# Interleaving the next image's preparation with an image's attention, and copying both transposed halves on ScalarE

**Profiler page.** How to read it: one execution, slowest core, us unless ns; L and a number is a source line. 1 busy time by engine, 2 the same in 40 slices (tenths; PEclk the granted TensorE clock), 3 DMA queues, 4 the chain that set the end, 5 groups by cost and what they waited for, 6 DMA issues and landing times.

```text
span 868.0 us, 17389 instructions
## 1 busy us (share of the span) xinstructions
PE 666.8 (77%) x5028; PEld 503.4 (58%) x5029; DVE 551.5 (64%) x1772; ACT 427.9 (49%) x1231; POOL 243.3 (28%) x411
## 2 busy tenths in 40 slices
PE   2997767699776779978767898776742399999953
PEld 1694344569534346964434597443441399998952
DVE  4435888776498868649787765887964144444434
ACT  1326536433753634356355325733711288787852
POOL 5100040130434001124400211631013355555540
PEclk9998998999999889999988999896985599999985
DMA  9800000000000000001000000100032122222236
GB/s 319 232 1 1 1 4 1 26 24 1 28 23 5 1 25 25 1 17 34 5 1 1 1 25 4 47 7 24 0 114 51 50 65 61 67 65 63 63 108 233
DMA packets 34220, 39.59 MB, mean 46 GB/s; under 512 B 11246, under 2 KB 26720, under 8 KB 33888
## 3 DMA queue, kind: packets, MB, share of 16 engines
q1 hardware_dynamic: 28592, 27.74, 10.6%
q0 software_dynamic: 4416, 9.00, 3.1%
q10 hardware_dynamic: 1152, 2.10, 0.7%
HBM read 25.39 MB, written 14.50 MB: 46 GB/s over the span
## 4 chain that ended last, share of the span: by engine, by line
PE 49%; DVE 26%; issue 9%; DMA 6%; POOL 5%; ACT 4%; SPq 1%; POOLq 1%; DVEq 0%; ACTq 0%
PE ps L1293 7%; PE ps L1506 6%; PE ps L1345 6%; DVE nmx L910 6%; DVE r_P L920 5%; PE ps L1287 4%; PE ps L1312 4%; PE ps L1615 3%; PE ps L1369 3%; PE ps L1599 3%; DMA R<-xs_d 3%; PE ps L1336 3%; ACT r_P L685 2%; POOL xs_d L625 2%; DMA kbdw<-z_d 2%
## 5 line engine op out<-in xcount | busy, mean ns | idle before, releaser
L685 ACT ACTIVATE r_P<-ps,nmx 128x225 f32<-128x225 f32 (+1 forms) x192 | 85.9, 465 | 44.1 <-DVE nmx L910 44.1
L827 ACT ACTIVATE R<-ps,R 128x128 f32<-128x128 f32 x292 | 83.5, 368 | 46.4 <-PE ps L1599 46.3
L1287 PE MATMUL ps<-ident,r_P 128*128 128x128 f32 (+1 forms) x384 | 62.0, 310 | 54.1 <-DVE r_P L920 45.4
L1287 PEld LDWEIGHTS ps<-ident,r_P 128*128 128x128 f32 (+1 forms) x384 | 48.6, 165 | 85.5 <-DVE r_P L920 69.5
L625 POOL DMA_INDIRECT xs_d<-pay,pos x64 | 62.3, 974 | 124.9 <-DVE pos L1090 106.7
L910 DVE TENSOR_REDUCE nmx<-ps 128x4 f32<-128x900 f32 (+1 forms) x64 | 73.5, 1154 | 24.9 <-PE ps L1369 24.9
L659 POOL DMA_INDIRECT z_d<-R x72 | 69.4, 964 | 68.7 <-DVE R L1258 46.0
L1369 PE MATMUL ps<-kbd,qT 64*128 64x450 f32 (+1 forms) x256 | 76.1, 697 | 6.7 <-ACT kbd L802 5.1
L1599 PE MATMUL ps<-R 128*128 128x128 f32 x584 | 79.0, 279 | 0.0
L1615 PE MATMUL ps<-fw_sb,R 128*128 x576 | 77.9, 278 | 0.0
L558 POOL TENSOR_TENSOR rstd<-vpe,minus_half 128x8 f32<-128x8 f32 x8 | 13.3, 1658 | 212.7 <-DVE vpe L885 212.7
(11 more groups left out here) (217 smaller groups left out, 1323.4 us busy)
## 6 DMA issues: line engine op xcount, KB each, us to landing
R<-xs_d SPq DMA_DIRECT2D x76, 65.0 KB, 1.8
kbdw<-z_d SPq DMA_DIRECT2D x8, 512.0 KB, 5.0
x_sb<-x SPq DMA_DIRECT2D x4, 512.0 KB, 3.4
w1k_sb<-w1k SPq DMA_DIRECT2D x1, 2048.0 KB, 10.0
w1v_sb<-w1v SPq DMA_DIRECT2D x1, 2048.0 KB, 14.7
fw_sb<-fw SPq DMA_DIRECT2D x1, 2048.0 KB, 10.5
fw_sb<-fw SPq DMA_DIRECT2D x4, 512.0 KB, 11.0
t_d<-r_P SPq DMA_DIRECT2D x4, 512.0 KB, 2.6
```

Source lines behind the costliest of these rows:

```text
L685: last = sc.activation(Pb[t % NRING][:, h, 0:m], bank(ph, name)[:, (h % 2) * m:(h % 2) * m + m], ACT.Exp, bias=nmx[:, t % NRING, h:h + 1], ...
L827: last = sc.activation(hT[:, r % 2, c, :], hid(r)[:, C * c:C * c + C], ACT.Gelu, bias=wx[:, r, O_B1 + c:O_B1 + c + 1])
L1287: last = tr(bank(ph, name)[0:m, k * j:k * j + k], src, ident[0:k, 0:k])
```

**Starting point.**

| what | value |
|---|---|
| median of 3 runs | 871.69 us (871.59 to 872.61) |
| the profiled execution: its time / its span | 869.9 us / 868.0 us |
| mean granted TensorE clock | 0.902 |
| TensorE matmul busy | 666.8 us (77%) |
| VectorE busy | 551.5 us (64%) |
| ScalarE busy | 427.9 us (49%) |
| GpSimd busy | 243.3 us (28%) |

**Computes.**

```python
q_c, k_c, v_c = qkv(layernorm(xs), qkv_cmp)                 # 1024 tokens, 128 channels, 4 heads
k_cmp = mlp(unfold(k_c) + pos); v_cmp = mlp(unfold(v_c))     # 4x4 blocks at stride 2: 225 keys
attn_cmp = softmax(q_c @ k_cmp.T * SCALE); out_cmp = (attn_cmp @ v_cmp) @ proj_cmp
idx = top_k(attn_cmp.sum(heads).mean(queries), 16)           # blocks for the next branch
k_slc, v_slc = take(blocks(k_s), idx), take(blocks(v_s), idx)        # 256 keys
out_slc = (softmax(q_s @ k_slc.T * SCALE) @ v_slc) @ proj_slc
out_win = window_attention(x, 7x7, bias_table)               # 25 windows of 49 tokens
g = sigmoid(mlp(xs)); t = x + g0*out_cmp + g1*out_slc + g2*out_win
out = t + sum over top 2 experts of w_e * mlp_e(layernorm(t))
```

**Patch.** The two programs of attention and seam become four stages per image (compressed tiles, windows, selected tiles, seam), and parts of the next image's preparation and of the previous image's router are written between the tiles of these stages on every engine. The PSUM banks are planned for the whole program by stage: scores have banks 0 to 3, transposed probabilities 4 and 5, inserted work mostly 6 and 7, and window scores always 0 and 1. Both halves of the transposed probabilities are copied by ScalarE, one tile later than before (`F_LAG`). The queries of the first two branches and the next image's block values also go to ScalarE. Key blocks for two heads instead of four take half the memory; window scores are two products of 64 rows in place of one of 128. The expert weights share the memory of the two layer weights, and are loaded after the last image's value layer.

```diff
-T_LAG = 2
-NRING = T_LAG + 1
+T_LAG = 2
+F_LAG = 3
+NRING = 3
...
-        fw_sb = sb("fw_sb", [128, E, WPK])
+        w1_sb = sb("w1_sb", [128, E * WPK])
+        w1k_sb = w1_sb[:, 0:2 * C * NPOS].rearrange("p (s n) -> p s n", s=NPOS)
+        w1v_sb = w1_sb[:, 2 * C * NPOS:4 * C * NPOS].rearrange("p (s n) -> p s n", s=NPOS)
+        fw_sb = w1_sb[:, :].rearrange("p (e n) -> p e n", e=E)
...
 (ScalarE)
+            def chunks_out(b, s, t, m1):
+                for a, m in enumerate((128, m1)):
+                    name = f"T{s}{t}{'ab'[a]}@{b}"
+                    act.wait_ge(*filled(name))
+                    dst = PT[0:m, a, :, 128 * (t % PSLOT):128 * (t % PSLOT) + 128]
+                    src = bank(name)[0:m, :].rearrange("p (h n) -> p h n", h=HEADS)
+                    if s == "c":
+                        sc.activation(dst, src, ACT.Copy, accum_out=impacc[0:m, a, t:t + 1]).then_inc(read_sem(name), 1)
+                    else:
+                        sc.activation(dst, src, ACT.Copy).then_inc(read_sem(name), 1)
...
+            def compressed_tiles(b):
+                h, prev = b + 1, b - 1
+                for t in range(NT + F_LAG):
+                    if t >= F_LAG:
+                        chunks_out(b, "c", t - F_LAG, M1)
                     if t < NT:
+                        exps(b, "c", t, NB)
+                    if t == 0 and h < B:
+                        for i in range(2):
+                            image_by_tokens(h, i)
...
 (VectorE)
-                def first_chunk(s, t):
-                    name = f"T{s}{t}a"
-                    dve.wait_ge(*filled(ph, name))
...
+            def selected_tiles(b):
+                for t in range(NT + F_LAG):
+                    if t < NT:
+                        maxima(b, "s", t, 256)
+                    if 1 <= t <= NT:
+                        divide(b, "s", t - 1, 256)
+                    if t == O_LAG + 1:
+                        branch_output(b, "s", 0, osT)
+                    if t in (1, 3, 5):
+                        gated_bias(b, t // 2)
...
 (TensorE)
+            def compressed_tiles(b):
+                h, prev = b + 1, b - 1
+                for t in range(NT + F_LAG):
+                    if 0 <= t - T_LAG < NT:
+                        turned_probabilities(b, "c", t - T_LAG, (M0, M1))
+                    if t + 1 < NT:
+                        scores(b, "c", t + 1, NB)
...
+                    if t == 0 and h < B:
+                        image_by_tokens(h)
+                    if t == 1 and prev >= 0:
+                        router_input(prev)
+                    if t == 2:
+                        window_projection(b, "qw", 0, 0)
+                        window_values(b, 0)
...
+                    if t == 6 and h < B:
+                        block_projection(h, "kc", 1)
+                    if t == 7 and h < B:
+                        block_projection(h, "vc", 2)
...
+            def window_stage(b):
+                h = b + 1
+                if h < B:
+                    key_layer(h, range(8))
...
+                    if h < B and g < W_EARLY + 6:
+                        key_layer(h, range(8 + 4 * (g - W_EARLY), 12 + 4 * (g - W_EARLY)))
...
+            def selected_tiles(b):
+                h = b + 1
+                for t in range(NT + F_LAG):
+                    if 0 <= t - T_LAG < NT:
+                        turned_probabilities(b, "s", t - T_LAG, (128, 128))
+                    if t + 1 < NT:
+                        scores(b, "s", t + 1, 256)
+                    if t < NT and h < B:
+                        value_layer(h, range(4 * t, 4 * t + 4))
...
+                    if t == NT and h < B:
+                        gate_hidden(h)
...
+            def seam(b):
+                h = b + 1
+                branch_output(b, "s", 1, (128, 128))
+                if h < B:
+                    first_scores(h)
...
+                for t in range(NT):
+                    branches_by_tokens(b, t)
+                if h < B:
+                    compressed_values_and_gates(h)
+                    slc_queries(h)
+                else:
+                    router_input(b)
+                    router_logits(b)
+                    ranks(b)
```

More of the change, by code:

```diff
@@ L81 @@
 NROW = ROW_BR + E
[L84 to L139, removed]
-    return plan, uses
@@ L143, with psum_plan, put, around @@
[L143 to L152, removed]
+def psum_plan():
+    plan, uses = {}, [0] * 8
+    def put(bank, name):
+        plan[name] = (bank, uses[bank])
+        uses[bank] += 1
+    def around(banks):
+        turn = itertools.cycle(banks)
+        def fill(*names):
+            for name in names:
+                put(next(turn), name)
+        return fill
+    def scores(s, t, b):
+        for k in range(2):
+            put(2 * (t % 2) + k, f"S{s}{t}{'ab'[k]}@{b}")
+    def turned(s, t, b):
+        for k in range(2):
+            put(4 + k, f"T{s}{t}{'ab'[k]}@{b}")
+    every = around(range(8))
+    every(*(f"{n}@0" for n in ("xt0", "xt1", "xh0", "xh1", "kc0", "kc1", "vc0", "vc1", "qc0", "qc1", "gh0", "gh1",
+                               "kw0", "kw1", "kw2")), "pb", "mk@0", "pc", "mv@0", "k2@0", "gv@0", "qs0@0", "qs1@0")
+    scores("c", 0, 0)
+    for b in range(B):
+        h = b + 1
+        extra = around((6, 7))
+        for t in range(NT + F_LAG):
+            if 0 <= t - T_LAG < NT:
+                turned("c", t - T_LAG, b)
+            if t + 1 < NT:
+                scores("c", t + 1, b)
+            extra(*compressed_extras(b, t))
+            if t >= NT + 1:
+                put(0, f"SW{t - NT - 1}@{b}")
+        extra = around((4, 5, 6, 7))
+        if h < B:
+            put(3, f"mk@{h}")
+        extra(f"imp@{b}", f"Oc1@{b}")
+        for g in range(W_EARLY, NGRP + OW_LAG):
+            if g < NGRP:
+                put(0, f"SW{g}@{b}")
+            if g == NGRP + 1:
+                scores("s", 0, b)
+            if 0 <= g - PW_LAG < NGRP:
+                extra(*(f"PW{p}@{b}" for p in pairs_of(g - PW_LAG)))
+            if 0 <= g - OW_LAG < NGRP:
+                extra(f"OW{g - OW_LAG}@{b}")
+            if g == SEL_STEP:
+                put(2, f"sel@{b}")
+        for t in range(NT + F_LAG):
+            if 0 <= t - T_LAG < NT:
+                turned("s", t - T_LAG, b)
+            if t + 1 < NT:
+                scores("s", t + 1, b)
+            if t == 0 and h < B:
+                put(6, f"mv@{h}")
+            if t == T_LAG - 1:
+                put(7, f"vt@{b}")
+            if t == O_LAG + 1:
+                put(7, f"Os0@{b}")
+            if t == NT and h < B:
+                put(0, f"gh0@{h}")
+                put(1, f"gh1@{h}")
+            if t == NT + 1 and h < B:
+                put(7, f"k2@{h}")
+            if t == NT + 2 and h < B:
+                put(2, f"qc0@{h}")
+                put(3, f"qc1@{h}")
+        extra = around((4, 5, 6, 7, 2, 3))
+        extra(f"Os1@{b}")
+        if h < B:
+            scores("c", 0, h)
+            extra(*(f"kw{i}@{h}" for i in range(len(WPARTS))))
+        extra(*(f"pj{t}@{b}" for t in range(NT)))
+        if h < B:
+            extra(f"gv@{h}", f"qs0@{h}", f"qs1@{h}")
+        else:
+            extra(f"tt0@{b}", f"tt1@{b}", f"rt@{b}", f"rk@{b}")
+    return plan, uses
@@ new lines, in hidden_from_bank, with hidden_keys_in_place @@
+            def hidden_from_bank(name, dst, biases):
+                act.wait_ge(*filled(name))
+                for a in range(2):
+                    last = sc.activation(dst[:, a, :], bank(name)[:, NB * a:NB * a + NB], ACT.Gelu, bias=biases[a])
+                last.then_inc(read_sem(name), 1)
+            def hidden_keys_in_place(h):
+                act.wait_ge(*copied(f"mk@{h}"))
+                for a in range(2):
+                    last = sc.activation(hk[:, a, :], hk[:, a, :], ACT.Gelu, bias=b1k[:, a:a + 1])
+                last.then_inc(hk_ready, 1)
@@ new lines, in second_weight, with opening @@
+            def second_weight(b):
+                act.wait_ge(ldif_ready, b + 1)
+                sc.activation(ldif[:, 1, :], ldif[:, 0, :], ACT.Exp).then_inc(lexp_ready, 1)
+            def opening():
+                for i in range(2):
+                    image_by_tokens(0, i)
+                for i in range(2):
+                    pixels(0, i)
+                for i in range(2):
+                    block_keys(0, i)
+                act.wait_ge(bq_ready, 1)
+                for i in range(2):
+                    queries(f"qc{i}@0", qT, i, 0)
+                for i in range(2):
+                    gate_hidden(0, i)
+                window_keys(0, 1)
+                act.wait_ge(*copied("pc"))
+                hidden_from_bank("mk@0", hk, [b1k[:, a:a + 1] for a in range(2)])
+                hidden_from_bank("mv@0", hv, [col(f"b1v{a}") for a in range(2)])
+                key_blocks(0)
+                gate_exp(0)
+                for i in range(2):
+                    queries(f"qs{i}@0", qTs, i, 1)
@@ L745, in seam @@
```

(187 more changed lines are left out.)

1388 lines of the change are left out of this document (701 added, 687 removed).

**Forecast.** TensorE's 126.46 us was taken to bound each 157.10 us period; 8 us of waits made about 134, saving 23 us three times (69). With 6 us from the opening, 871.7 - 69 - 6 gave about 797 us, range 765 to 832.

**After the run.** Change in run time: -3.3%.

| | before | after |
|---|---|---|
| median | 872.14 us (871.59 to 872.61, 4 runs) | 843.39 us (842.62 to 844.91, 4 runs) |
| ratio | 1 | 0.9673 (95% interval 0.9656 to 0.9689) |
| span of the profiled execution | 868.0 us | 841.0 us |
| TensorE / VectorE / ScalarE busy | 666.8 / 551.5 / 427.9 us | 665.6 / 478.1 / 451.7 us |

The kernel became 28.7 us faster, where 75 us were forecast and 765 us was the lower, 832 us the upper end of the range.

A forecast was written before the change was run, and what follows sets the result against it.

The forecast's parts named there:

- The floor of a period is thus TensorE's own 126.46 us: One image's period, 157.10 us before: TensorE's busy time, 126.46 us, is the least it can take.
- Waits between engines that take their work in order should cost another 8 us: In each period, in-order waits between engines add 8 us to TensorE's floor, giving about 134 us, 23 us less.
- The last image has nothing to overlap ... nothing there: Last image and expert stage: with nothing to overlap and the expert stage unchanged, no time is gained or lost.
- The opening loses the window queries and values, about 6 us: Opening, before the first maxima: window queries and values leave it, saving about 6 us.
- The expert stage with its loads stays as it is: Expert stage: it and its loads are unchanged, so no gain was counted there.
- ScalarE's tile then costs ... an estimated 3.9 us: Attention tiles: four exponentials, accumulator reads and two copies take 3.9 us; in selected tiles ScalarE is about as tight as TensorE.
- VectorE and ScalarE per image: Busy time per image: VectorE falls from 115.85 to about 102 us, ScalarE rises from 75.05 to about 85, perhaps 90.
- The way to the other side: Interleaved tiles: ScalarE holds the score banks, a period grows past 157 to some 163 us, total near 885; slower has 0.05.

**Why the prediction was wrong.**

**The measured outcome and its main cause.** The kernel gained 28.7 us (872.14 to 843.39), by emptying three seams from some 63.5 to some 19.7 us each. It did not gain the 75 us that were forecast, because the work that was written between the compressed tiles was not hidden there: those stages grew from 29.8, 29.6, 30.4 and 30.4 us to 48.1, 53.2, 51.1 and 49.7 us, 82 us in all. The cause of half of this growth is the order of ScalarE's program, a ring of waits: ScalarE copies out inserted results, which TensorE produces late in a tile, before it copies out the transposed probabilities, whose banks TensorE needs to begin the next tile. With these two exchanged and nothing else, the kernel took 798.5 us in place of 843.4; the wait of the second image's transposes for ScalarE fell from 8.2 to 0.3 us, and the compressed stages gave back 42.5 us. The other 39.4 us stayed, with TensorE busy for 37.8 of the 40.7 us of the second image's stage: they go with the moved work itself, 17.8 us of TensorE's busy time in that stage, which had 9.6 us free before.

In the terms of the forecast, the 48 us that are missing are 28.6 us in the three periods (a period is the time from one image's first maxima to the next's) and 22.6 us in the last image, less 3.3 us by which the opening did better.

**"The floor of a period is thus TensorE's own 126.46 us": right.** The second image's four stages have 122.8 us of TensorE's busy time after the change (40.90 + 28.71 + 39.02 + 14.17), and 120.6 us with ScalarE's order exchanged.

**"Waits between engines that take their work in order should cost another 8 us": this is the first step that failed.** The mechanism is the one named, but its size was a guess, worked out from no row. The second image's period is 145.1 us long and has 22.3 us in which TensorE does nothing, 12.3 of them in the compressed tiles; with ScalarE's order exchanged it has 11.0. The three periods saved 14.8, 11.2 and 14.5 us, 40.4 us and not 69. With ScalarE's order exchanged they saved 75.8 us (128.1, 131.7 and 131.8 us long, from 154.0, 156.3 and 157.1), a little more than was forecast: the forecast took it for granted that inserted work fills holes, and that is a matter of the order on every engine, not of free time alone.

**"The last image has nothing to overlap ... nothing there": the second step that failed.** The last image has no seam to lose, but its compressed tiles still take in the third image's router and its own window queries and values: TensorE is busy for 37.16 us there in place of 20.77, and the stage grew by 19.3 us. Its selected tiles, which have no value layer to take in, grew by 5.1 us (30.0 to 35.1): VectorE adds the gated bias of the three projections there (24 instructions, 575.3 to 591.8 us, 2.2 us in front of every second tile's maxima), which in the kernel before stood in the third seam (516.6 to 522.9 us). VectorE has next to no idle time between these tiles; that it sets their pace is read from the trace, and no run moved this work back. The windows gained 1.8 us. From its first maxima to the end of its mixing the image grew from 101.3 to 123.9 us, 22.6 us. Moved work has to be booked twice: where it leaves, and where it arrives, also in rounds where nothing leaves. With the better order 13.8 us of this stay (115.1 us). That the run with ScalarE's order exchanged came out at 798.5 us, next to the forecast of 797, is thus in part luck: the periods' surplus of 7 us and an opening 2.4 us better than forecast made up for most of it.

**"The opening loses the window queries and values, about 6 us": right in kind, too small,** it lost 9.3 us. **"The expert stage with its loads stays as it is": right,** 226.4 us before and 226.5 us after, from the last statistics to the end.

**"ScalarE's tile then costs ... an estimated 3.9 us" and may become the limit: too high, and not the limit.** The estimate added the exponentials and the reads of their accumulators, which overlap in the trace: four exponentials with their reads in the second image's fourth compressed tile start at 216.04 and end at 217.85 us, 1.8 us. In the kernel before with both copies on ScalarE and nothing else changed, where ScalarE works with next to no gap, a whole selected tile of four exponentials and two copies took 2.75 us (296.57 to 299.32 us). In the changed kernel's selected tiles ScalarE is busy for 29.5 of 41.1 us and TensorE for 39.0. When the first half of the copies was put back on VectorE, in the order of the changed kernel, the time was 840.4 us, hardly less than 843.4; with the better order it was 807.7 us and so 9 us worse there than on ScalarE. And the kernel before gained 10 us from both copies on ScalarE alone (870.1 to 859.8 us). So the division of the copies, which the change also made, was neither what held the gain back nor a mistake.

**VectorE and ScalarE per image,** forecast at about 102 and 85 to 90 us: 96.1 and 81.1 us in the second image.

**The way to the other side,** interleaved programs that wait for each other at every tile, was near the right mechanism, with the wrong size: ScalarE did hold banks for too long, but those of the transposed probabilities and not of the scores, and by its order and not by its load. This took the 42.5 us that the exchanged order recovered, but no period grew past the old one (139.3, 145.1 and 142.6 us after).

The Trainium skill, page "Perfetto Trace Analysis", section "Optimization Strategy", says that a gap which repeats on the engine that should be full can mean too little SBUF or PSUM for the next tile. A gap before the transposes repeated here, of about 1.4 us, and the banks of the transposes were indeed what TensorE waited for; but the run with ScalarE's order exchanged closed it in the same two banks, so these are enough once they are not held for so long. Whether more banks would have closed it in the old order, no run shows.

**What to carry to other kernels.**

When work is interleaved into a loop that several engines share, write down for each engine what the next tile needs from it first, and put inserted work behind that on every engine: a copy that waits for inserted results must not stand ahead of a copy that frees a bank of the main loop. Look for the fault in the waits of two engines on each other within one tile, with neither of them full; moving one of the two copies to another engine did not cure it here (843.4 to 840.4 us), and exchanging the order did (798.5 us). Book moved work at both ends and on every engine, in the first and the last round too.

**What the runs showed of the hardware that was not expected.**

An exponential with an accumulator output shows in the rows as two ScalarE instructions, of 0.44 and 0.20 us at 216.04 and 216.37 us, but the next exponential starts at 216.46 us: in the kernel after a pair costs 0.42 us of the engine's time and not 0.64. Adding the means of the two groups overstates ScalarE by half.

```profile
216.04 0.44 ACT L783 ACTIVATE r_P<-ps,nmx 128x225 f32<-128x225 f32 x1
216.37 0.20 ACT L783 ACTIVATION_READ_ACCUMULATOR r_P<-ps,nmx 128x1 f32 x1
216.46 0.44 ACT L783 ACTIVATE r_P<-ps,nmx 128x225 f32<-128x225 f32 x1
```

In the kernel after, ScalarE's copy of a half takes 0.586 to 0.627 us and its exponentials in the selected tiles 0.491 us on average, close to the kernel before (0.606 and 0.476 us). Of ScalarE's time two copies in a row cost less than two such durations: where both were on ScalarE in the kernel before, the next tile's exponentials start 0.95 us after the first of two copies (298.37 and 299.32 us). These are the groups of the second image, 202.9 to 348 us.

```profile
L783 ACT ACTIVATE r_P<-ps,nmx 128x256 f32<-128x256 f32 x24 | 11.1, 491 | 5.0 <-DVE nmx L1061 5.0
...
L799 ACT ACTIVATE R<-ps 128x512 f32<-128x512 f32 x16 | 8.9, 627 | 0.0
L797 ACT ACTIVATE R<-ps 97x512 f32<-97x512 f32 x8 | 4.7, 592 | 0.0
L797 ACT ACTIVATE R<-ps 128x512 f32<-128x512 f32 x8 | 4.7, 586 | 0.0
```

TensorE's granted clock changed with the stages. In the second image's windows it rose from 0.85 to 1.00 with the key layer beside them (TensorE busy for 22.40 of 30.7 us, then for 28.71 of 31.1), and in the selected tiles from 0.88 to 1.00 with the value layer (24.20 of 32.4, then 39.02 of 41.1). In the compressed tiles it went from 0.94 to 0.89: it fell to 0.50 (1.2 GHz) about the end of one gap of 1.34 us and stayed there from 222 to 225 us, and eight transposes in that time took 1.94 us. With ScalarE's order exchanged the gaps were gone, the clock was 1.00 for the 30 us from 200 us on, and the same eight transposes took 1.09 us. The fall came in one of six such gaps (1.23 to 1.45 us each), so one idle gap seems to have cost more than itself here; why this one, no run shows.
